# Conv kernel on 8 cores: low-rank filter product stacked and added from PSUM, filter arithmetic moved from GpSimd to VectorE and ScalarE

**Profile.** One profiled execution on the slowest core, in us unless ns is written; L12 is line 12 of the kernel. 1 busy time (PEld: TensorE's weight loads), 2 busy tenths in 40 slices (PEclk: granted clock), 3 DMA queues, 4 the chain that ended last, 5 costly groups with the idle time before them and its releaser, 6 DMA issues.

```text
span 207.8 us, 2358 instructions; the slowest of 8 cores (206.1 to 207.8 us)
## 1 busy us (share of the span) xinstructions
PE 178.5 (86%) x939; PEld 104.5 (50%) x939; DVE 177.6 (85%) x177; ACT 85.5 (41%) x98; POOL 72.9 (35%) x61
## 2 busy tenths in 40 slices
PE   2999359960799479999389999999999999999994
PEld 1876324530355135555135555555555555555564
DVE  0388799999999999999999999999999996099421
ACT  5767667940540699320964311531017111100000
POOL 3001979979499999996000000000000000000000
PEclk9999999996589958999958999999999999999999
DMA  5999991000000000000000000000001950000367
GB/s 149 257 303 327 337 323 40 0 0 0 3 0 0 0 3 0 0 0 3 0 0 0 0 0 3 0 0 0 5 0 71 389 173 0 0 0 3 158 268 205
DMA packets 5099, 15.70 MB, mean 76 GB/s; under 512 B 1624, under 2 KB 2904, under 8 KB 4696
## 3 DMA queue, kind: packets, MB, share of 16 engines
q1 hardware_dynamic: 5088, 15.55, 22.7%
HBM read 8.99 MB, written 6.55 MB: 75 GB/s over the span
## 4 chain that ended last, share of the span: by engine, by line
PE 48%; DVE 30%; issue 8%; DMA 7%; ACT 3%; SPq 2%; DVEq 0%; ACTq 0%
PE ps L1015 48%; DVE common L807 8%; DMA w_full<-w0t_dram 7%; DVE w_lo L779 4%; DVE t_rows L823 4%; DVE t_rows L833 3%; DVE u L843 3%; DVE stats L671 2%; ACT w_hi L518 2%; DVE root L736 1%; SPq L319 1%; DVE turn_in L712 1%; ACT prod L498 0%; ACT w_lo L490 0%; ACT prod L568 0%
## 5 line engine op out<-in xcount | busy, mean ns | idle before, releaser
L1015 PE MATMUL ps<-u,w_hi 128*128 128x395 f16 (+3 forms) x588 | 112.3, 352 | 19.6 <-ACT u L556 8.2
L1015 PEld LDWEIGHTS ps<-u,w_hi 128*128 128x128 f16 x588 | 60.2, 104 | 68.7 <-issue 11.7
L1015 PE MATMUL ps<-u,w_lo 128*128 128x395 f16 (+3 forms) x294 | 52.7, 330 | 0.0
L1015 PEld LDWEIGHTS ps<-u,w_lo 128*128 128x128 f16 x294 | 28.6, 98 | 20.2
L568 ACT ACTIVATE prod<-ps,bias,evac_scale 128x800 f32<-128x800 f32 x16 | 16.0, 1017 | 48.4 <-PE ps L1015 45.6
L546 ACT ACTIVATE u<-t_rows,row_scale 128x1600 f16<-128x1600 f32 (+1 forms) x12 | 18.0, 1516 | 28.5 <-DVE t_rows L833 25.3
L807 DVE SCALAR_TENSOR_TENSOR common<-xs 128x1600 f32<-128x1600 f32 (+2 forms) x16 | 29.2, 1826 | 0.0
L843 DVE SCALAR_TENSOR_TENSOR u<-t_rows,row_scale,u 128x1600 f16<-128x1600 f32 (+1 forms) x14 | 24.0, 1723 | 0.2
L873 DVE SCALAR_TENSOR_TENSOR xs<-prod,xs 128x800 f32<-128x800 f32 x24 | 22.3, 984 | 0.0
L986 PE MATMUL ps<-lora 8*128 8x256 f32 x36 | 16.1, 637 | 4.0 <-DMA lora<-lora_dram 4.0
L986 PEld LDWEIGHTS ps<-lora 8*128 8x128 f32 x36 | 11.7, 330 | 7.0 <-DMA lora<-lora_dram 4.0
(11 more groups left out here) (83 smaller groups left out, 139.0 us busy)
## 6 DMA issues: line engine op xcount, KB each, us to landing
xs<-x_dram SPq DMA_DIRECT2D x6, 800.0 KB, 14.8
out_dram<-xs SPq DMA_DIRECT2D x3, 1600.0 KB, 6.1
xs<-x_dram SPq DMA_DIRECT2D x4, 400.0 KB, 17.1
w_full<-w0t_dram SPq DMA_DIRECT2D x2, 768.0 KB, 15.3
out_dram<-xs SPq DMA_DIRECT2D x1, 1200.0 KB, 5.3
w_full<-w0t_dram SPq DMA_DIRECT2D x2, 384.0 KB, 16.0
out_dram<-xs SPq DMA_DIRECT2D x1, 200.0 KB, 3.5
out_dram<-xs SPq DMA_DIRECT2D x1, 120.0 KB, 2.2
```

The source lines that it names most:

```text
L1015: return nc.tensor.matmul(plane(ps[:, bank_of(k, co) + bank, 0:(t1 - t0) * W])[:, :, o0:o1], w[:, ci, UNITS[s][1][k], kw, co * P:(co + 1) ...
```

**Old kernel.**

| | before |
|---|---|
| time, median of 3 runs | 210.2 us (209.89 to 210.5) |
| span of the profiled execution, slowest core | 207.8 us (cores: 206.1 to 207.8) |
| that execution's mean granted clock on the slowest core | 0.943 |
| TensorE (PE) busy | 178.5 us, 86% |
| VectorE (DVE) busy | 177.6 us, 85% |
| ScalarE (ACT) busy | 85.5 us, 41% |
| GpSimd (POOL) busy | 72.9 us, 35% |
| chain that ended last | PE 48%, DVE 30%, issue 8%, DMA 7%, ACT 3% |

**Reference program.**

```python
# x: (8, 256, 80, 80) f32, W0: (256, 256, 3, 3), lora_A: (8, 256*9), lora_B: (256, 8)
def gn(v, G=32, eps=1e-5):              # group norm: 8 channels to a group, per image
    m, s = mean_and_var_of_group(v)
    return (v - m) / sqrt(s + eps)

def conv_lora(x, W0, lora_A, lora_B):   # 3x3, stride 1, padding 1
    base  = conv(x, W0)
    low   = conv(x, lora_A.reshape(8, 256, 3, 3))
    return base + 2.0 * einsum('or,brhw->bohw', lora_B, low)

out = x + conv_lora(gn(x), W0, lora_A, lora_B)
```

**Modification.**

- The low-rank factors are loaded by three transfers from ScalarE's queue, on 16 partitions, with the second factor laid out twice in a block-diagonal form whose zeros GpSimd writes first. One matmul then makes two taps: 10 products in place of 18. The tile lies in `common`.
- VectorE adds each product, scaled, straight from PSUM to the filter (`merge`, 10 instructions). The copies out of PSUM are gone, and so are GpSimd's six additions.
- The filter's norm is taken of the merged filter; the separate norm of the low-rank factors is gone.
- VectorE makes the pair filters for both channel halves at once (`filter_step`, 3 instructions of 128x1536 for each pair), and all `w_lo` tiles (`lo_w`). ScalarE takes the centring that GpSimd did, the mean shares and `evac_scale`. GpSimd keeps only the memsets and the halo copies.
- ScalarE rounds and transforms in another order; 14 warm-up matmuls in place of 9, behind a wait for the first mean; the first product waits for all ten merges.
- The order of the large transfers on the sync queue stays: x of channels 0 to 127, the filter, x of channels 128 to 255.

```diff
-MERGE_ROWS = (0, 2, 1)
-ACT_KEEPS = (2, 5, 6, 7, 8, 9)
-DVE_KEEPS = (0, 1, 3, 4)
-LORA_NORM_BANK, W_NORM_BANK = 7, 3
-
-WARM_BANK, WARM_PRODUCTS, WARM_COLS = 4, 9, 256
+LORA_PART = 8
+LORA_B = TAPS * TAPS * CH
+W_NORM_BANK = 2
+
+WARM_BANK, WARM_PRODUCTS, WARM_COLS = 3, 14, 256
 W_PARTS = ((0, 6), (6, 9))
 TILE_ROWS = 4
...
-        w_scaled = lora[:, 0:NC * TAPS, :].rearrange("p (c t) n -> p c (t n)", c=NC)
-
-        delta = [prod[:, c, 0:TAPS, :].rearrange("p j n -> p (j n)")[:, 0:TAPS * TAP_COLS] for c in range(NC)]
-
-        lora_junk = common[0:RANK].rearrange("p c t k w -> p (c t k w)").bitcast(BF16)
+
+        lora = common[0:2 * RANK].rearrange("p c t k w -> p (c t k w)")
+        lora_bb = lora[:, LORA_B:LORA_B + 2 * CH]
+        w_flat = w_full[:].rearrange("p c t n -> p c (t n)")
         w_junk = w_lo[:].rearrange("p c j t n -> p (c j t n)").bitcast(BF16)
...
 
             c, m = n // MERGES, n % MERGES
             cols = min(2, TAPS * TAPS - 2 * m) * CH
-            return delta[c][:, 2 * m * CH:2 * m * CH + cols], ps[:, n % 8, 0:cols]
-
-        def g_row(c, kh):
-            return w_full[:, c, TAPS * kh:TAPS * (kh + 1), :].rearrange("p t n -> p (t n)")
-
-        def g_parts(m):
-
-
-            pair, c = m // NC, m % NC
-            kept = [prod[:, c, j, 0:TAP_COLS] for j in range(4)]
-            return (kept[2], kept[1], kept[0]) if pair == 0 else (kept[2], g_row(c, 1), kept[3])
-
-        def transform_of(n):
-
-            return (n - FOLDED) // (2 * NC) * NC + W_ORDER[n][0]
+            return w_flat[:, c, 2 * m * CH:2 * m * CH + cols], ps[:, n % 8, 0:cols]
+
+        def g_rows(kh):
+            return w_full[:, :, TAPS * kh:TAPS * (kh + 1), :].rearrange("p c t n -> p c (t n)")
+
+        def point_filter(j):
+            return prod[:, :, SLOT_OF[j], 0:TAP_COLS]
 
         def g_tile(n):
-
             c, j = W_ORDER[n]
-            if n < FOLDED:
-                return g_row(c, 0 if j == 0 else TAPS - 1)
-            _, odd, total = g_parts(transform_of(n))
-            return odd if j in (2, 4) else total
+            if j in ENDS:
+                kh = 0 if j == 0 else TAPS - 1
+                return w_full[:, c, TAPS * kh:TAPS * (kh + 1), :].rearrange("p t n -> p (t n)")
+            return prod[:, c, SLOT_OF[j], 0:TAP_COLS]
 
         def w_part(w, n):
             c, j = W_ORDER[n]
...
 
-            sp.dma_start(lora[0:RANK], lora_t).then_inc(lora_loaded, 16)
             load_x(0)
             for c in range(NC):
...
+            nc.gpsimd.memset(lora_bb, 0.0).then_inc(zeros_ready, 1)
...
-            def mean_shares(c):
-                ...
-            def centre(c):
-                ...
-            def merge(c, kh):
-                ...
-            def filter_pair(m):
-                ...
-            def end_low(n):
-                ...
...
             copy_halo(0)
-            ...
             copy_halo(1)
-            ...
...
             def w_square_sum(c, part):
 
                 (t0, t1), at = W_PARTS[part], 2 * c + part
-                act.wait_ge(w_loaded[c][part], 16)
+                act.wait_ge(merged, MERGES * c + (MERGES if part else 3))
                 nc.scalar.activation(w_junk[:, (9 * c + t0) * CH:(9 * c + t1) * CH],
                                      w_full[:, c, t0:t1, :].rearrange("p t n -> p (t n)"), ACT.Square,
                                      accum_out=w_squares[:, at:at + 1]).then_inc(squares_ready, 1)
-
-            def keep_delta(n):
-
-                act.wait_ge(delta_ready, n + 1)
...
 
-                    act.wait_ge(merged[n // 2], n % 2 + 1)
+                    act.wait_ge(merged, MERGES * (n // 2 + 1))
                 else:
 
-                    act.wait_ge(g_ready, 2 * transform_of(n) + (2 if W_ORDER[n][1] in (2, 4) else 1))
+                    act.wait_ge(g_ready, (n - FOLDED) // NC + 1)
                 nc.scalar.activation(w_part(w_hi, n), g_tile(n), ACT.Identity, scale=w_scale[:]).then_inc(whi_ready, 1)
 
-            def round_first_w():
-
...
+            def mean_shares(c):
+
+                act.wait_ge(mean_ready, c + 1)
+                nc.scalar.activation(bias[:, :, c], share_table[:], ACT.Identity, scale=neg_mean[:, c:c + 1]
+                                     ).then_inc(bias_ready, 1)
 
...
+            act.wait_ge(zeros_ready, 1)
+            nc.scalar.dma_start(lora[0:RANK, 0:LORA_B + CH], lora_t.rearrange("r t n -> r (t n)")
+                                ).then_inc(lora_loaded, 16)
+            nc.scalar.dma_start(lora[RANK:2 * RANK, 0:LORA_PART * CH],
+                                lora_t[:, 1:1 + LORA_PART, :].rearrange("r t n -> r (t n)")).then_inc(lora_loaded, 16)
+            nc.scalar.dma_start(lora[RANK:2 * RANK, LORA_B + CH:LORA_B + 2 * CH], lora_t[:, TAPS * TAPS, :]
+                                ).then_inc(lora_loaded, 16)
             act.wait_ge(consts_ready, CONSTS)
             nc.scalar.activation(root_first[:], eps_tiny[:], ACT.Sqrt)
-            act.wait_ge(lora_loaded, 16)
-            lora_square_sum(0, lora_a.rearrange("r t n -> r (t n)"))
-            lora_square_sum(1, lora_b)
+            act.wait_ge(tables_ready, 1 + len(MEAN_SHARES) + NJ)
             take_stats(0, 0)
-            keep_delta(2)
             take_stats(0, 1)
-            keep_delta(5)
-            for part in range(2):
-                w_square_sum(0, part)
-            keep_delta(6)
-            keep_delta(7)
             take_root(0)
-            for part in range(2):
-                w_square_sum(1, part)
+            w_square_sum(0, 0)
+            w_square_sum(0, 1)
+            centre(0, 0, 1)
+            w_square_sum(1, 0)
+            w_square_sum(1, 1)
 
             act.wait_ge(scale_ready, 1)
-            round_first_hi(0, lambda: keep_delta(8))
-            keep_delta(9)
-
+            round_first_hi(0)
             act.wait_ge(w_scale_ready, 1)
-            round_first_w()
-            round_w(1)
+            for n in range(2):
+                round_w(n)
+            nc.scalar.activation(evac_scale[:], evac_table[:], ACT.Identity, scale=w_power[:]).then_inc(evac_ready, 1)
             take_stats(1, 0, lambda: round_hi(0, 0, 1))
             take_stats(1, 1)
-            scale_row(0, 2)
-            round_w(2)
             centre(0, 1, 3)
             take_root(1)
-            scale_row(0, 1)
-            round_w(3)
+            for n in range(2, FOLDED):
+                round_w(n)
+            centre(0, 1, 1)
 
             act.wait_ge(scale_ready, 2)
             round_first_hi(1)
-            for n in range(2, FOLDED):
-                scale_end(n)
             round_hi(0, 1, 1)
-            for kh in (2, 1):
-                scale_row(1, kh)
-            round_hi(1, 0)
-            round_w(FOLDED)
+            for n in range(FOLDED, FOLDED + 2 * NC):
+                round_w(n)
+            for c in range(NC):
+                round_hi(1, c)
+                mean_shares(c)
 
             act.wait_ge(evac_ready, 1)
             for s in range(len(UNITS) - 1):
@@ -625,14 +490,6 @@
                     act.wait_ge(y_done, Y_HALF_0)
                 for k, co in PRODUCTS:
                     evacuate(s, k, co)
-                    if s == 0 and k == 0:
-
-                        if co == 0:
-                            round_hi(1, 1)
-                            round_w(FOLDED + 1)
-                        else:
-                            for n in range(FOLDED + NC, FOLDED + 2 * NC):
...
-            def keep_delta(n):
-
+            def merge(n):
+
+                part, delta = merge_part(n)
+                if n % MERGES in (0, 3):
+                    dve.wait_ge(w_loaded[n // MERGES][n % MERGES // 3], 16)
                 dve.wait_ge(delta_ready, n + 1)
-                to, bank = kept(n)
-                nc.vector.tensor_scalar(to, bank, LORA_SCALE, None, ALU.mult).then_inc(dve_kept, 1)
+                nc.vector.scalar_tensor_tensor(out=part, in0=delta, scalar=LORA_SCALE, in1=part,
+                                               op0=ALU.mult, op1=ALU.add).then_inc(merged, 1)
+
+            def filter_step(m, step):
+
+
+                p = (PA, PB)[m]
+                total, odd = (point_filter(j) for j in (PAIR_A, PAIR_B)[m])
+                out, kh, scalar, other = ((odd, 2, p * p, g_rows(0)), (total, 1, p, odd), (odd, 1, -p, odd))[step]
+                if step == 0:
+                    dve.wait_ge(merged, NC * MERGES)
+                elif step == 1:
+                    dve.wait_ge(g_step, m + 1)
+                else:
+
+                    dve.wait_ge(g_ready, 2 * m + 1)
+                nc.vector.scalar_tensor_tensor(out=out, in0=g_rows(kh), scalar=scalar, in1=other, op0=ALU.mult,
+                                               op1=ALU.add).then_inc(g_ready if step else g_step, 1)
 
...
                 dve.wait_ge(norm2_ready, 1)
-                nc.vector.scalar_tensor_tensor(out=w_bound[:], in0=ps[:, W_NORM_BANK, 0:1], scalar=2.0,
```

(148 more changed lines are left out.)

37 lines of the change are left out of this document (1 added, 36 removed).

**Outcome.** Run time went down by 4.8%.

The changed kernel takes 200.05 us (199.99 and 200.10) where the kernel before takes 210.24 us: a ratio of 0.9516, with a 95% interval from 0.9498 to 0.9534, or 10.2 us less. The span of the profiled execution fell from 207.8 to 198.2 us, by 9.6 us. These are the runs at an undisturbed granted clock (with some cores at about 0.85 the changed kernel took 220.86 and 224.38 us); the chips of the experiments lowered the clock in most runs, so each experiment has the time of the kernel before on its own chip beside it, times there are medians of all runs, and a ratio leaves out the runs in which one half of the chip was held back more than the other.

The account below looks back on a forecast made before the run. The prediction took the start of unit 2, set mostly by VectorE's chain of waits, as the bound, with TensorE unbroken afterwards. Unit 2 near 98 us instead of 104.7 gains 6.7 us: 210.2 - 6.7 = 203.5 us, range 199.5 to 207.5.

Parts of the forecast that it names:

- While GpSimd works, VectorE's instructions take longer, by some 33 us in sum: VectorE from 22 to 98 us: 33 us of lengthening while GpSimd works, removed by the change.
- strongest way to the other side: VectorE's lengthening isn't due to GpSimd and stays; unit 2 later, about 224 us; chance of slower by over 0.3%: 0.06.
- The filter's path on VectorE adds 20.5 us and takes 3 away: VectorE: merges 6 us, w_lo tiles 4, filter steps 10.5 added; PSUM copies and low-rank norm, 3 us, removed.
- The first product starts near 33 us instead of 30.4, and unit 0 ends near 65: TensorE's start: merges wait for the filter's last transfer, first product near 33 us; unit 0 ends near 65, not 68.5.
- Unit 1 starts near 71 us: TensorE at unit 1: ScalarE rounds both channel halves before evacuating unit 0, so unit 1 starts near 71 us.
- Unit 2 starts near 98 us and finds its operands there: TensorE at unit 2: starts near 98 us instead of 104.7 with operands ready, 6.7 us gained.
- Nothing in the change touches the 100.57 us of units 2 to 5: TensorE from 104.68 us: 594 matmuls without a break, 0.169 us each, unchanged.
- the slow restart of unit 1: TensorE at unit 1: first matmuls after the gap run slow, as 18 that took 5.84 us; costs 2.8 us.
- The rival explanation: Filters: GpSimd's slow chain delivered them late, the change makes them sooner; stated with the experiments, no chance given.

**Why the prediction was right, and where a term was missing.**

The main cause of the measured 10.2 us is that VectorE was freed of a hold-up, not that GpSimd's results came late: GpSimd's arithmetic had lengthened VectorE's instructions by 33 us. The change removes that and gives VectorE 17 us of work instead, so that unit 2, from which TensorE runs without a break in both kernels, starts at 97.79 us instead of 104.68. The prediction said 203.5 us, in a range from 199.5 to 207.5; measured were 200.05 us. Point by point:

- **While GpSimd works, VectorE's instructions take longer, by some 33 us in sum: right.** With GpSimd's arithmetic in the kernel before cut to 8 columns, VectorE's same instructions sum to 144.4 us instead of 177.6, which is 33.2 us less, and the kernel took 187.8 us where the one before took 216.3 on the same chip (part of this is a higher clock; core against core at an undisturbed clock it is some 26 us). With 32 additions put back on GpSimd in the changed kernel, which nobody waits for, an 800-column instruction went from 0.98 back to 2.59 us and the kernel to 249.2 us (near 238 at the usual clock, an estimate). So the prediction's strongest way to the other side, that the lengthening isn't due to GpSimd and the kernel gets slower, to about 224 us, fell. The page SBUF — State Buffer of the Trainium skill, section "Who interferes with whom", says that a VectorE instruction with two SBUF inputs contends with a GpSimd instruction that reads SBUF and not with one that only writes it; by that rule the load that reads should lengthen `t_rows` and `w_lo` but not the merges out of PSUM, and a load of memsets should lengthen none of these. The runs agree: 2.59, 2.56 and 0.54 us (3.75 for seven) under the reading load, and 0.98, 1.01 and 0.53 us (3.74 for seven) under the writing one.
- **The filter's path on VectorE adds 20.5 us and takes 3 away: right.** VectorE's busy time is 161.5 us in the changed kernel against 144.4 in the kernel before with the lengthening taken out: 17.1 us net, against 17.5. (The ten merges took 5.6 us, the six pair-filter steps 10.6.)
- **The first product starts near 33 us instead of 30.4, and unit 0 ends near 65: nearly.** It started at 34.59 us, since all ten merges, the norm and its four squares stand ahead of it, and unit 0 ended at 63.6 us. The lost start is made up inside unit 0: VectorE had the row scale of the other half of the channels at 47.9 us instead of 51.0, and TensorE waited 3.08 us ahead of the second half of unit 0's products in place of 8.20.
- **Unit 1 starts near 71 us: right, at 70.79.** The reason given, that ScalarE rounds both halves of unit 1 before it evacuates unit 0, holds as far as the chain goes: TensorE waited 7.17 us for that evacuation. But the rounding itself waited for VectorE's last `t_rows` at 68.0 us, so VectorE set the time. The prediction gives no sum that leads to 71, so how close it came is in part luck. With the pair-filter steps on VectorE cut to 16 columns, unit 1 started at 65.53 us. What another order on ScalarE would give wasn't tried.
- **Unit 2 starts near 98 us and finds its operands there: right, at 97.79,** against 104.68 before.
- **Nothing in the change touches the 100.57 us of units 2 to 5: wrong, and this is the step that made the forecast 3.4 us too long.** The 100.57 us held 24 matmuls that took 6.98 us, 0.29 each on average, behind a gap of 4.31 us; the granted clock was 0.50 from 104.7 to 110 us and 1.00 from 111 us on. With the gap gone they take 4.23 us, at a clock of 1.00, and units 2 to 5 take 97.8 us: 2.75 us more gained than was forecast. The prediction priced the slow restart of unit 1, which is still there (24 matmuls in 6.83 us), and didn't look for that of unit 2. The page TensorE: Matmul & The Clock Gate of the Trainium skill, section "What's actually happening", gives an idle state of 1.2 GHz beside the busy one of 2.4; the trace agrees, with a granted clock of 0.50 behind the gap and 1.00 without it. Of the other 0.65 us, 0.2 are the start at 97.79 us instead of 98, and the rest is that the time fell by 0.6 us more than the profiled span, which the trace doesn't explain.

The rival explanation, that GpSimd's slow chain made the filters late, fell: in the kernel before, with all of GpSimd's work kept but the filters of points 1 to 4 made without its pair filters, the time was 216.8 us against 216.3 (ratio 0.9991, interval 0.9909 to 1.0073), and unit 2 still started at 104.15 us. For the rest of GpSimd's results, the trace of the kernel before has no wait of another engine that GpSimd ended, on any core.

Where the rest of the 33 us went: 17.1 are spent on the moved work. Of these the first three pair-filter steps cost 6.2 us of the time (193.8 us in a single run with the six steps cut to 16 columns, where the changed kernel takes 200.05), 5.26 by the start of unit 1 and 0.91 by fewer slow matmuls behind a shorter gap; the second three, equally long, cost nothing that shows, because TensorE is busy with unit 1 meanwhile. And not all of what VectorE gained moves unit 2: it had unit 2's operands ready at 95.5 us, while TensorE was in unit 1 until 97.79.

**What to carry to other kernels.**

Before work is given to an idle GpSimd, compare the length of VectorE's two-input instructions with GpSimd busy and idle: here 72.9 us on the side engine cost the bottleneck 33 us, more than most of the same work took on VectorE itself (17 us net). When a gap ahead of TensorE is about to close, add to the sum the slow matmuls behind it, read from the rows of that gap. And price moved work by where it stands: three instructions cost 6 us ahead of unit 1, and three of the same size cost nothing that shows while TensorE works on unit 1.

**What the runs showed of the hardware.**

- Under the additions on GpSimd, the hold-up isn't proportional to the size of the held instruction: one of a single column went from 0.16 to 1.77 us, one of 800 columns from 0.98 to 2.59, both by 1.6 us, near the 1.8 us that the shortest of GpSimd's additions took. That fits an instruction that waits for a GpSimd instruction to end. The page SBUF — State Buffer of the Trainium skill, section "Who interferes with whom", calls such contention an exclusive lock; that the hold-up is nearly the same for both sizes agrees with it.
- The 32 additions of 128x768 on GpSimd vary too: 1.80 us at the shortest and 2.48 at the longest beside a busy VectorE. That they are held in turn would explain it, and isn't shown.
- A GpSimd memset, which reads nothing, still held up VectorE's two centrings (2.60 us for 1.08, 1.70 for 0.67) and two copies of 32 columns (1.74 and 1.77 us for 0.15 to 0.2), so "writes only" isn't free for every instruction: 5.4 us of VectorE's time in all, against 38.9 for the load that reads.
